# Two row halves of the array for the score products of a head pair, and score chunks of eight heads

### Which function is being tuned?

```python
# layer 0: q = x, k = v = context
qh = (q @ Wq.T + bq)   # split into 16 heads of 8
kh = (k @ Wk.T + bk)
vh = (v @ Wv.T + bv)
attn = einsum('bhqd,bhkd->bhqk', qh, kh) / sqrt(8)
attn = where(mask == 0, -1e9, attn)
out = einsum('bhqk,bhkd->bhqd', softmax(attn), vh)
x = layernorm(out @ Wo.T + bo + q) * ln_gamma + ln_beta
# layer 1: each token sees the three context rows around its index
q = rmsnorm(x) @ Wq.T;  k, v = rmsnorm(ctx) @ Wk.T, rmsnorm(ctx) @ Wv.T
w = where(abs(pos - idx) <= 1, relu(q k / sqrt(8)) ** 2, 0)
out = x + (w / max(sum(w), 1e-6)) v @ Wo.T
```

### What does the change do?

The head pair's two 48-row parts are moved to rows 0 and 64 of `qst` and `kst`, each with its own mask row and its own maximum rows. The duplicated, half-zero layout of `qst` and the two memsets of it are gone. A score product takes 49 or 51 rows of one half, the two heads of a pair stand one after the other in the program and write to different banks. `scores_kq` has 16 products with 128 columns per batch instead of 8 with 256; `scores_qk` still has 16. Chunks have eight heads in both banks, two chunks per batch, and each waits until both banks are free. The DMAs of the maximum rows, of the mask row and of the constant rows are issued once per half.

```diff
-    MASK_ROW = 2 * E_ROWS
+    HALF = 64
+    MASK_ROW = E_ROWS
-        qst = [sb(f"qst{i}", [P, T, 2, GT], BF16) for i in range(2)]
+        qst = [sb(f"qst{i}", [P, T, GT], BF16) for i in range(2)]
...
             def read_q(p):
                 for e in range(2):
-                    sp.dma_start(qst[p][E_ROWS * e:E_ROWS * (e + 1), :, e, :],
+                    sp.dma_start(qst[p][HALF * e:HALF * e + E_ROWS, :, :].rearrange("p t n -> p (t n)"),
                                  head_rows(q_scr[p], e)).then_inc(q_stacked[p], 16)
...
             def copy_mask_row(p):
-                sp.dma_start(kst[p][MASK_ROW:MASK_ROW + 1, :, :],
-                             mrow[0:1, None, :].to_broadcast([1, T, GT])).then_inc(k_stacked[p], 16)
+                for e in range(2):
+                    at = HALF * e + MASK_ROW
+                    sp.dma_start(kst[p][at:at + 1, :, :],
+                                 mrow[0:1, None, :].to_broadcast([1, T, GT])).then_inc(k_stacked[p], 16)
...
                         sp.wait_ge(ok, b.value(plus=1))
-                        sp.dma_start(qs[M_ROW + i:M_ROW + i + 1, :, :, at:at + S].rearrange("p t e n -> p (t e) n"),
-                                     m[:, :]).then_inc(m_stacked, 16)
+                        for e in range(2):
+                            row = HALF * e + M_ROW + i
+                            sp.dma_start(qs[row:row + 1, :, at:at + S], m[T * e:T * (e + 1), :]).then_inc(m_stacked, 16)
...
-            pool.memset(qst[1][0:2 * E_ROWS, :, :, :].rearrange("p t e n -> p (t e n)").bitcast(F32), 0.0).then_inc(qst_zero, 1)
...
                     if c == 0:
-                        pe.wait_ge(m_stacked, cur.value(32, 32))
-                    pe.wait_ge(exp_ok, cur.value(4, c - 1))
-                    for i in range(2):
-                        t = 2 * c + i
-                        last = nc.tensor.matmul(ps_b[c % 2][:, 2 * P * i:2 * P * (i + 1)],
-                                                kst[p][0:B_ROWS, t, at:at + S],
-                                                qst[p][0:B_ROWS, t, :, at:at + S], start=True, stop=True)
+                        pe.wait_ge(m_stacked, cur.value(64, 64))
+                    pe.wait_ge(exp_ok, cur.value(4, 2 * c))
+                    for t in range(4 * c, 4 * c + 4):
+                        for e in range(2):
+                            rows = slice(HALF * e, HALF * e + B_ROWS)
+                            last = nc.tensor.matmul(ps_b[e][:, (t % 4) * P:(t % 4 + 1) * P],
+                                                    kst[p][rows, t, at:at + S],
+                                                    qst[p][rows, t, at:at + S], start=True, stop=True)
                     last.then_inc(b_ps, 1)
...
                     if c == 0:
                         pe.wait_ge(m_hi_ok, ahead.value())
                         pe.wait_ge(m_lo_ok, ahead.value())
-                    else:
-                        pe.wait_ge(a_max, ahead.value(4, 0 if c == 1 else c - 1))
-                    for h in range(4 * c, 4 * c + 4):
-                        t, e = h // 2, h % 2
-                        last = nc.tensor.matmul(ps_a[c % 2][:, (h % 4) * P:(h % 4 + 1) * P],
-                                                qst[p][0:A_ROWS, t, e, at:at + S],
-                                                kst[p][0:A_ROWS, t, at:at + S], start=True, stop=True)
+                    pe.wait_ge(a_max, ahead.value(4, 2 * c))
+                    for t in range(4 * c, 4 * c + 4):
+                        for e in range(2):
+                            rows = slice(HALF * e, HALF * e + A_ROWS)
+                            last = nc.tensor.matmul(ps_a[e][:, (t % 4) * P:(t % 4 + 1) * P],
+                                                    qst[p][rows, t, at:at + S],
+                                                    kst[p][rows, t, at:at + S], start=True, stop=True)
...
                 to_tokens()
                 scores_kq(0)
                 scores_qk(0)
-                scores_kq(1)
-                scores_qk(1)
                 to_features()
                 select(1, selv_ps)
                 l1_transpose()
-                scores_kq(2)
                 out_proj0()
-                scores_qk(2)
+                scores_kq(1)
                 l1_query()
-                scores_kq(3)
+                scores_qk(1)
                 select(0, selk_ps)
-                scores_qk(3)
```

More of the change, by code:

```diff
@@ L216, in xattn_kernel @@
         rows_loaded = sem("rows_loaded")
-        pool_setup, ones_ok, qst_zero, vpad_ok = sem("pool_setup"), sem("ones_ok"), sem("qst_zero"), sem("vpad_ok")
+        pool_setup, ones_ok, vpad_ok = sem("pool_setup"), sem("ones_ok"), sem("vpad_ok")
         wt_ok, bv_ok, c0_ps, c0_ok = sem("wt_ok"), sem("bv_ok"), sem("c0_ps"), sem("c0_ok")
@@ L300, in read_k @@
                 for e in range(2):
-                    sp.dma_start(kst[p][E_ROWS * e:E_ROWS * (e + 1), :, :].rearrange("p t n -> p (t n)"),
+                    sp.dma_start(kst[p][HALF * e:HALF * e + E_ROWS, :, :].rearrange("p t n -> p (t n)"),
                                  head_rows(k_scr[p], e)).then_inc(k_stacked[p], 16)
             def copy_mask_row(p):
-                sp.dma_start(kst[p][MASK_ROW:MASK_ROW + 1, :, :],
-                             mrow[0:1, None, :].to_broadcast([1, T, GT])).then_inc(k_stacked[p], 16)
+                for e in range(2):
+                    at = HALF * e + MASK_ROW
+                    sp.dma_start(kst[p][at:at + 1, :, :],
+                                 mrow[0:1, None, :].to_broadcast([1, T, GT])).then_inc(k_stacked[p], 16)
             def fill_constant_rows(p):
[L310 to L313, removed]
+                for e in range(2):
+                    at = HALF * e
+                    sp.dma_start(qst[p][at + MASK_ROW:at + MASK_ROW + 1, :, :],
+                                 ones[0:1, None, :].to_broadcast([1, T, GT])).then_inc(ones_in[p], 16)
+                    sp.dma_start(kst[p][at + M_ROW:at + M_ROW + 2, :, :],
+                                 ones[0:2, None, :].to_broadcast([2, T, GT])).then_inc(ones_in[p], 16)
             def load_idx(g, p):
@@ L357, in step @@
                     sp.wait_ge(q_written, 48)
-                    sp.wait_ge(qst_zero, 2)
                     read_q(0)
@@ L391, in step @@
                         write_k(k_scr[p], i)
-                    sp.wait_ge(b_ps, g.value(4 * GROUP, -4 * GROUP))
+                    sp.wait_ge(b_ps, g.value(2 * GROUP, -2 * GROUP))
                     read_q(p)
@@ L593, in scores_qk @@
                     if c == 0 and ahead.it is None and ahead.first in (0, GROUP):
-                        pe.wait_ge(ones_in[p], 16 * 2)
+                        pe.wait_ge(ones_in[p], 16 * 4)
                     if c == 0 and ahead.it is None and ahead.first == 0:
@@ L599, in scores_qk @@
                         pe.wait_ge(q_stacked[p], gh.value(32, 32))
-                        pe.wait_ge(k_stacked[p], gh.value(48, 48))
+                        pe.wait_ge(k_stacked[p], gh.value(64, 64))
                     if c == 0:
@@ L630, in values @@
                             for j in range(4):
-                                h = 8 * half + 2 * j + e
+                                t = 4 * half + j
+                                h = 2 * t + e
                                 last = nc.tensor.matmul(ps_tok[32 * j:32 * j + 32, P * half:P * (half + 1)],
                                                         vpad[cur.first % 2][:, h, :],
-                                                        probs[cur.first % 2][:, h // 4, (h % 4) * P:(h % 4 + 1) * P],
+                                                        probs[cur.first % 2][:, 2 * half + e, j * P:(j + 1) * P],
                                                         start=(e == 0), stop=(e == 1))
@@ L800, in exps @@
                     if cur.within(B):
-                        act.wait_ge(b_ps, cur.value(4, c + 1))
+                        act.wait_ge(b_ps, cur.value(2, c // 2 + 1))
                         if c == 0:
@@ L889, in step @@
                     act.wait_ge(mT_ps, b.value(plus=1))
-                    act.wait_ge(m_stacked, b.value(32))
+                    act.wait_ge(m_stacked, b.value(64))
                     act.activation(m_hi[:, :], ps_a[0][0:H, 0:P], ACT.Copy).then_inc(m_hi_ok, 1)
@@ L919, in _ @@
         def _(dve):
-            nc.vector.memset(qst[0][0:2 * E_ROWS, :, :, :].rearrange("p t e n -> p (t e n)").bitcast(F32), 0.0).then_inc(qst_zero, 1)
             dve.wait_ge(vec_in, 16)
@@ L933, in maxima @@
                     if ahead.within(B):
-                        dve.wait_ge(a_ps, ahead.value(4, c + 1))
+                        dve.wait_ge(a_ps, ahead.value(2, c // 2 + 1))
                         if c == 0:
                             dve.wait_ge(mT_ps, ahead.value())
-                        nc.vector.tensor_reduce(negmax[:, 4 * c:4 * c + 4], ps_a[c % 2][:, :].rearrange("p (h k) -> p h k", h=4),
```

(5 more changed lines are left out.)

### What does the profiler show before the change?

One profiled execution on the slowest core, in us unless ns is written; L12 is line 12 of the kernel. 1 busy time (PEld: TensorE's weight loads), 2 busy tenths in 40 slices (PEclk: granted clock), 3 DMA queues, 4 the chain that ended last, 5 costly groups with the idle time before them and its releaser, 6 DMA issues.

```text
span 340.0 us, 9431 instructions
## 1 busy us (share of the span) xinstructions
PE 261.5 (77%) x2882; PEld 191.0 (56%) x2882; DVE 234.5 (69%) x650; ACT 204.2 (60%) x676; POOL 221.7 (65%) x460
## 2 busy tenths in 40 slices
PE   4501796689869895989598797999598939999863
PEld 1101363567648663767376575776386728776542
DVE  5301644498859886988678676988588937997653
ACT  2500465477748774877557584977477735786730
POOL 8510725189738985797649664997479844878651
PEclk9999999599989999999979797999989978999975
DMA  7776366333551646155615535245603440100101
GB/s 221 257 182 214 105 206 208 100 124 106 166 200 42 211 142 209 51 183 166 208 51 156 177 114 179 84 167 164 201 18 90 156 154 5 34 2 3 35 0 33
DMA packets 41486, 43.56 MB, mean 128 GB/s; under 512 B 4324, under 2 KB 35428, under 8 KB 40676
## 3 DMA queue, kind: packets, MB, share of 16 engines
q1 hardware_dynamic: 41300, 43.07, 40.6%
q10 hardware_dynamic: 144, 0.00, 0.0%
HBM read 27.99 MB, written 14.68 MB: 125 GB/s over the span
## 4 chain that ended last, share of the span: by engine, by line
POOL 43%; issue 24%; PE 14%; DMA 11%; ACT 3%; SPq 2%; DVE 1%; POOLq 1%; ACTq 0%
DMA kst<-mrow 7%; POOL onehot L489 5%; POOL rkv L529 4%; POOL t L474 4%; POOL kv L496 4%; POOL rstd L464 4%; POOL o1a L510 3%; POOL x L481 3%; DMA cg<-in_ctx_dram 3%; POOL xb L523 3%; PE ps_a L608 2%; POOL rk L554 2%; PE ps_tok L632 2%; PE ps_prep L721 2%; POOL q L560 2%
## 5 line engine op out<-in xcount | busy, mean ns | idle before, releaser
L937 DVE TENSOR_REDUCE negmax<-ps_a 128x4 f32<-128x512 f32 x128 | 85.0, 667 | 37.9 <-PE ps_a L608 37.5
L608 PE MATMUL ps_a<-kst,qst 97*128 97x128 bf16 x512 | 55.1, 237 | 40.0 <-DMA kst<-mrow 33.2
L804 ACT ACTIVATE probs<-ps_b 128x512 f32<-128x512 f32 x128 | 77.5, 607 | 6.5 <-PE ps_b L583 2.9
L608 PEld LDWEIGHTS ps_a<-kst,qst 97*128 97x128 bf16 x512 | 41.1, 106 | 48.1 <-issue 42.1
L583 PE MATMUL ps_b<-qst,kst 99*128 99x256 bf16 x256 | 53.5, 294 | 3.1 <-ACT probs L804 2.6
L683 PE MATMUL ps_sel<-kv,onehot 128*128 128x128 bf16 x576 | 47.2, 232 | 1.6 <-DVE prodv L1010 1.5
L683 PEld LDWEIGHTS ps_sel<-kv,onehot 128*128 128x128 bf16 x576 | 41.1, 105 | 5.4 <-DVE prodv L1010 3.2
L510 POOL TENSOR_TENSOR o1a<-prodv 128x128 f32<-128x128 f32 x32 | 14.6, 457 | 39.8 <-DVE prodv L1010 39.8
L632 PE MATMUL ps_tok<-probs,vpad 128*32 128x128 f32 x1024 | 35.1, 278 | 0.0
L632 PEld LDWEIGHTS ps_tok<-probs,vpad 128*32 128x32 f32 x1024 | 26.4, 111 | 7.6 <-issue 4.9
L721 PE MATMUL ps_prep<-wrest,cTv 128*128 128x384 f32 x64 | 30.3, 557 | 0.0
(11 more groups left out here) (96 smaller groups left out, 631.1 us busy)
## 6 DMA issues: line engine op xcount, KB each, us to landing
qst<-q_scr SPq DMA_DIRECT2D x16, 384.0 KB
kst<-k_scr SPq DMA_DIRECT2D x16, 384.0 KB
q_scr<-q SPq DMA_DIRECT2D x8, 384.0 KB, 3.1
k_scr<-k SPq DMA_DIRECT2D x8, 384.0 KB, 2.7
xT<-in_xT_dram SPq DMA_DIRECT2D x8, 256.0 KB, 4.0
cTk<-in_ctxT_dram SPq DMA_DIRECT2D x8, 256.0 KB, 4.3
maskb<-in_mask_dram SPq DMA_DIRECT2D x8, 256.0 KB, 4.6
cg<-in_ctx_dram SPq DMA_DIRECT2D x8, 256.0 KB, 9.2
```

The source lines that it names most:

```text
L608: last = nc.tensor.matmul(ps_a[c % 2][:, (h % 4) * P:(h % 4 + 1) * P], qst[p][0:A_ROWS, t, e, at:at + S], kst[p][0:A_ROWS, t, at:at + S], ...
L804: act.activation(probs[cur.first % 2][:, c, :], ps_b[c % 2][:, :], ACT.Exp, scale=SCALE).then_inc(exp_ok, 1)
L937: nc.vector.tensor_reduce(negmax[:, 4 * c:4 * c + 4], ps_a[c % 2][:, :].rearrange("p (h k) -> p h k", h=4), AX.X, ALU.max, negate=True).th ...
```

### What were the times without the change?

| | before |
|---|---|
| median of 3 runs | 347.04 us (345.62 to 350.21) |
| the profiled execution | 341.79 us, span 340.0 us |
| granted TensorE clock, mean | 0.932 of full |
| PE / PE weight loads busy | 261.5 us (77%) / 191.0 us (56%) |
| VectorE / ScalarE / GpSimd busy | 234.5 / 204.2 / 221.7 us (69% / 60% / 65%) |

### What happened to the run time?

The kernel now needs 6.7% more time.

The changed kernel took 368.34 us (median of 10 runs, 361.14 to 378.88) where the one before took 345.18 us (median of 10, 338.39 to 350.21): 1.067 times as long, with a 95% interval of 1.058 to 1.076. It was forecast faster and is slower. Some executions of a kernel are some per cent longer than its others whatever the edit, so medians and ranges here are of all runs and ratios are of the fast runs alone.

The account below looks back on a forecast made before the run. The prediction took PE to bound the middle of the run and DMA the group boundaries. From 347 us it took 13 us for overlapping halves and added 5 us for boundary DMA, giving 339 us, range 328 to 349.

Parts of the forecast that it names:

- the two heads of a pair would work in the array at once: In the score products: overlapping halves could cut PE time per step from 1.78 us to 0.9 us at full clock.
- the 0.7 us counted on: Per step, the 32 score products were to take 1.1 us at the value products' pace, saving 0.7 us.
- TensorE is the engine that sets the steps no transfer holds up: Mid-run, PE was put first, busy 33.9 of 40 us, ahead of VectorE at 32.3 and ScalarE at 27.6.
- half of the saving would reach the end: In 25 steps not waiting for DMA: 0.4 us each, somewhat more at reduced clock, together 13 us less.
- the sum: Whole kernel: 347 - 13 + 5 = 339 us.
- the DMA side: At seven group boundaries: extra maxima issues before the k read and a second mask row cost 0.8 us each, 5 us more.
- The coarser chunks: In the score products: both banks of a chunk must be free before PE refills either; no separate size given.
- the strongest way to the other side: Score products: halves don't overlap, leaving only coarser chunks and extra DMA issues, 352 us; slower by over 2% had chance 0.12.

### Why was the prediction wrong?

The main cause of the slowdown is the longer queue of DMA issues on SyncE. Each pair of maximum rows and each mask row is written by two DMAs instead of one. This alone, put on the kernel before with its full rows and fine chunks, made it 5.0% slower (357.6 us against 346.25; interval 1.034 to 1.066). Taken away from the changed kernel, it brought the ratio from 1.067 (368.34 us against 345.18) to 1.036 (354.63 against 344.87). What is left after that, 3.6%, is as much as the kernel before lost with coarse chunks and the second head's rows at 64 (359.69 us against 343.64), so the new rows and chunks are a second cause, not much smaller than the first. The parts add up to more than the whole, so none of them has an exact share.

- **That the two heads of a pair would work in the array at once: right.** Eight products of 128 columns took 0.23 us where four had taken it. The Trainium skill, in "TensorE: Matmul & The Clock Gate", Part 3, says that matmuls in different row groups of the array run concurrently; by this rule the trace agrees, 0.23 us for eight instead of four. The saving per step, 0.9 us at full clock, was even larger than the 0.7 us counted on. The busy time of the score products fell from 108.6 us to 57.5 us, of which 28.5 us are the halves and the rest came with the coarse chunks alone (86.0 us).
- **That TensorE is the engine that sets the steps no transfer holds up, so that half of the saving would reach the end, 13 us in all: wrong.** This is the step that failed. Once in four steps TensorE waits for the stacked q and k of a new group of batches, the boundary; the step after it waits for no transfer. It took 7.93 us before and 7.78 us after, and 7.94 us with the coarse chunks alone. TensorE's share of 33.9 us in 40 had been read as the bound, with VectorE at 32.3 next to it, and GpSimd was left out of the sum. In such a step of the kernel before GpSimd was busy 7.53 of 7.98 us, VectorE 7.45 and TensorE 7.03; TensorE waited 0.90 us for GpSimd, and GpSimd for no other engine. Of the chain that ended last GpSimd had 43% and TensorE 14%. A faster TensorE ends little of GpSimd's work earlier. That GpSimd is the bound is read from the traces; no run made GpSimd's work lighter. The granted clock fell as well, from 0.93 to 0.87 in the middle, but to 0.87 also in the kernel before with only the issues doubled, so the smaller work of TensorE isn't needed for it. Runs of the kernel before at 0.931 and at 0.889 took 342.97 and 342.42 us, so the clock's mean alone doesn't set the time.
- **That the DMA side would cost 0.8 us at each of seven boundaries, 5 us in all: the right place, but far too small.** The seven boundary steps took 14.8 us more, 2.1 us each, and the seven steps before them, which the sum left out, 7.8 us more. In the boundary the issues cost not 1 us but 1.6 us ahead of the k read in the changed kernel (four writes in 2.8 us, against two in 1.2 us), and 1.5 to 3.1 us in the kernel with the doubled issues alone. The 9.85 us from the issue of the k read to the first product, on which the sum built, was the shortest of the kernel's last five groups, whose median was 11.6 us, and 12.2 us in the changed kernel. In the boundary steps the granted clock was 0.66 instead of 0.81, and TensorE was busy 9.2 us of each instead of 8.2 us in spite of its smaller work; how much of the 2.1 us this makes wasn't separated. In the step before the boundary the context load stands behind the same queue, and ScalarE waited for it 3.4 us with TensorE behind it, where it had waited 1.05 us in the same group before (38.7 us in the whole profile against 23.5, with one wait at the start of 20.1 and 16.7 us in them).
- **That moving the head's rows costs nothing: an unspoken assumption, and most likely wrong.** With the second head's rows at 64 to 111 instead of 48 to 95, and the rest as in the kernel with coarse chunks, the time was 1.036 times that of before instead of 1.013. The two ratios were measured on different chips and their intervals overlap (1.022 to 1.050 and 1.001 to 1.024), and longer memsets at the start have some 2 us of the difference. The load of the context, which stands behind the read of q in the queue, landed 8.6 to 9.1 us after its issue in the three kernels with the rows at 48, and 9.3 to 10.7 us in the eight with rows at 64. Why the same bytes to other rows take longer wasn't settled.
- **The coarser chunks**, named as part of the strongest way to the other side, cost little: alone they took 345.46 us against 346.25, a ratio of 1.013 (1.001 to 1.024). In the trace the step two after the boundary went from 7.6 to 8.0 us in most groups. The same sentence had the halves not overlapping, which they do; so it pointed to the right side in part for the wrong reason, with 352 us against the measured 368.

What is left open: how much the overlap gives back. The run that was to take the overlap away (the products of a half in a row) left it in place, 0.24 us for eight products. The nearest comparison is between the kernel before with coarse chunks and the rows at 64, without overlap, and the changed kernel with the number of issues restored, with it: both are at 1.036 (1.022 to 1.050 and 1.024 to 1.048), and the step after the boundary takes 7.95 and 8.04 us, so no gain is visible. They differ in the layout of q as well. The large packets of the q read aren't to blame: with 1 KB packets again the changed kernel took 373.44 us. Sums of the parts don't match to better than some 9 us, the size of a difference between two chips that no edit explains.

### What carries over to other kernels?

Before giving an engine less work, find a step that no transfer holds up, look at what that engine waits for in it, and ask which wait would end earlier; look at every engine, and at the chain that ended last. Here TensorE had the largest share of the middle, 33.9 of 40 us, and yet waited for GpSimd, 0.90 to 1.18 us, in six of the seven steps that follow a boundary. Count DMA issues and not only bytes: where one queue serves tiny row writes, group reads and prefetches, two more issues in a step delay what stands behind them, and the one other order that was tried only moved the wait (with the k read put first the kernel took 374.17 us). When a layout is moved to suit one engine, time the transfers into it by themselves.

### What did the runs show of the hardware?

- The order of products in the two halves didn't matter: alternating, or four of one half and then four of the other, eight took 0.23 and 0.24 us from start to start.
- The reads of q and k move 768 KB each by only part of the transfer engines. In the kernel before, in a microsecond in which only 1 KB packets were moved, those of the q read (busy us of PE, PE loads, VectorE, ScalarE, GpSimd, then granted clock, DMA share and GB/s):

```profile
192.00:193.00 1.00, 1.00 (x9) 0.88 (x8) 0.34 (x2) 0.74 (x3) 0.19 (x1) 0.50 0.37 131
```

  A share of 0.37 of 16 engines is 5.9 of them. The Trainium skill, in "DMA: Bandwidth & Descriptors", section "Why a DMA increments its semaphore by 16 and not by 1", says that a DMA runs on the largest number of engines up to 16 that divides the slowest dimension of both sides; for six terms on one side and 48 rows on the other that is six, and the trace agrees with its 0.37.
- A write of eight 256-byte rows held the queue as long as one of sixteen, or longer: 1.31 us for two in the changed kernel, 0.58 us for one in the kernel before. Splitting this small write halved nothing.
- With rows 64 to 111 as the target of the reads instead of 48 to 95, the context load behind them landed later in every trace (9.3 to 10.7 us after its issue, against 8.6 to 9.1 us), and by about 2 us in the pair that differs least (10.7 against 8.6 us, and 4.7 against 2.8 us for the residual's load).
- In the steps at a group's boundary the granted clock was 0.81 in the kernel before and 0.66 in the changed one, and 0.97 or more in the means of the other steps. Of the two levels, 2.4 and 1.2 GHz, the lower one came in the middle of the run mostly in the steps in which TensorE stands and waits for the reads, also where its work hadn't become smaller (0.68 with the doubled issues alone).
